# Attention norms of the tail laid out by tile instead of by head block, and computed in one place

**Profile.** One profiled execution on the slowest core, in us unless ns is written; L12 is line 12 of the kernel. 1 busy time (PEld: TensorE's weight loads), 2 busy tenths in 40 slices (PEclk: granted clock), 3 DMA queues, 4 the chain that ended last, 5 costly groups with the idle time before them and its releaser, 6 DMA issues. The chain is left out here.

```text
span 4100.8 us, 77112 instructions
## 1 busy us (share of the span) xinstructions
PE 3756.8 (92%) x20508; PEld 3133.7 (76%) x20508; DVE 2520.2 (61%) x7400; ACT 2113.2 (52%) x5215; POOL 1188.9 (29%) x1524
## 2 busy tenths in 40 slices
PE   3699999999849999999999699999996999999997
PEld 1599999999739999999999666666664677777775
DVE  9644454445475555555555477777774767777675
ACT  0466666666424444444454366666662444444442
POOL 0333330000132222222222233333332444444442
PEclk9899999999869999999999899999997999999998
DMA  1133332323312222222222233333334333333331
GB/s 63 57 106 116 114 116 106 116 113 116 114 46 86 85 85 86 86 85 86 86 86 85 87 99 101 102 102 102 100 97 134 103 113 108 127 102 115 110 103 39
DMA packets 224349, 398.12 MB, mean 97 GB/s; under 512 B 32794, under 2 KB 114842, under 8 KB 224314
## 3 DMA queue, kind: packets, MB, share of 16 engines
q1 hardware_dynamic: 177306, 271.66, 19.6%
q10 hardware_dynamic: 25184, 84.56, 5.2%
q0 software_dynamic: 21824, 41.50, 3.4%
HBM read 253.23 MB, written 167.66 MB: 103 GB/s over the span
## 5 line engine op out<-in xcount | busy, mean ns | idle before, releaser
L1257 PE MATMUL ps_h<-w_next,features_t_parts 128*128 128x346 f32 (+2 forms) x7680 | 1545.6, 347 | 0.0
L1257 PEld LDWEIGHTS ps_h<-w_next,features_t_parts 128*128 128x128 f32 x7680 | 1238.2, 189 | 109.8 <-issue 53.0
L1008 POOL TENSOR_TENSOR features_t_parts<-features_t,features_t_parts 128x512 fp32r<-128x512 f32 x160 | 203.2, 1270 | 1103.1 <-ACT features_t_parts L1073 1103.1
L1066 ACT ACTIVATE features_t<-ps_t,bias_c 128x128 f32<-128x128 f32 x1296 | 370.6, 369 | 281.6 <-PE ps_t L1251 274.8
L707 PE MATMUL ps_h<-w,x_norm_t 128*128 128x346 f32 x2844 | 466.2, 321 | 1.6 <-DVE x_norm_t L628 1.6
L707 PEld LDWEIGHTS ps_h<-w,x_norm_t 128*128 128x128 f32 x2844 | 457.8, 189 | 8.4 <-issue 1.9
L1052 ACT ACTIVATE weights_steep<-ps_b,exponent_shifts 128x64 f32<-128x64 f32 x656 | 215.6, 329 | 460.8 <-DVE exponents L1158 460.8
L1145 DVE TENSOR_REDUCE edge_max<-ps_b 128x4 f32<-128x256 f32 x164 | 69.7, 425 | 462.1 <-PE ps_b L1227 462.1
L1183 DVE SCALAR_TENSOR_TENSOR state<-state,base_scale,ps_a 128x256 f32<-128x256 f32 x648 | 267.4, 474 | 2.5 <-PE ps_a L1243 2.4
L1902 PE MATMUL ps_rot<-g_xn_t,wq 128*128 128x512 f32 x960 | 251.0, 413 | 11.9 <-DMA g_xn_t<-x_norm_t_parts 11.9
L628 DVE TENSOR_TENSOR x_norm_t<-ps_h,x_norm_t 128x512 fp32r<-128x512 f32 x79 | 54.7, 692 | 307.7 <-ACT x_norm_t L559 307.7
(11 more groups left out here) (354 smaller groups left out, 6355.2 us busy)
## 6 DMA issues: line engine op xcount, KB each, us to landing
state<-h_table SPq DMA_DIRECT2D x166, 520.0 KB, 3.5
h_table<-next_rows SPq DMA_DIRECT2D x80, 520.0 KB, 2.7
h_table<-h_rows ACTq DMA_DIRECT2D x79, 520.0 KB, 2.7
g_xn_t<-x_norm_t_parts SPq DMA_DIRECT2D x80, 512.0 KB, 5.7
x_norm_t_parts<-x_norm_t ACTq DMA_DIRECT2D x79, 512.0 KB, 3.4
gnn_out<-next_rows SPq DMA_DIRECT2D x80, 256.0 KB, 2.0
x_rows<-in_x_dram SPq DMA_DIRECT2D x78, 256.0 KB, 2.6
g_x_sum<-in_x_dram SPq DMA_DIRECT2D x39, 512.0 KB, 3.8
```

The costliest lines, as they stand in the source:

```text
L1008: e.tensor_tensor(ft[:, p, 1, D:HC], ff[:, 1, :], ft[:, p, 0, D:HC].bitcast(f32), ALU.subtract).then_inc(S["second_ready"], 1)
L1066: last = e.activation(ff[:, j, b * P:(b + 1) * P], pst[:, b * P:(b + 1) * P], ACT.Relu, bias=bcol[:, 4 * j + b:4 * j + b + 1])
L1257: last = e.matmul(out, ft[:, p, a, k * P:(k + 1) * P], w[:, b, k, c0:c1], start=(k == 0 and n == 0), stop=(k == KH - 1 and n == 2))
```

**Old kernel.**

- median of 3 runs: 4101.18 us
- profiled execution: 4102.41 us, its span 4100.8 us
- granted TensorE clock, mean: 0.967
- PE busy: 3756.8 us (92%)
- DVE busy: 2520.2 us (61%)
- ACT busy: 2113.2 us (52%)
- POOL busy: 1188.9 us (29%)
- the tail's rounds: from about 3128 us to the end
- PE's idle time before the norm matmuls (L1927) in the tail: 37.1 us

**Reference program.**

```python
q, k, v = (qkv[0], qkv[1], qkv[2])          # 8 heads of 64 channels
q = jax.nn.elu(q) + 1.0
k = jax.nn.elu(k) + 1.0
kv = jnp.einsum('bhnd,bhne->bhde', k, v)
k_sum = jnp.sum(k, axis=2)
out = jnp.einsum('bhnd,bhde->bhne', q, kv)
normalizer = jnp.einsum('bhnd,bhd->bhn', q, k_sum)
out = out / (normalizer[..., None] + EPS_NORM)
out = out @ out_w.T + out_b
```

**Change tried.** Each tile of 128 nodes gets 32 rows of the PSUM bank, and in them the eight heads twice (rows 0 to 7 and 8 to 15), summed over the four channel blocks. The norms are then 128 x 128 and not 128 x 512, and are written as four diagonal blocks of a 128 x 512 matrix that is zero elsewhere. The matrices of ones that place and spread them are rebuilt for the new rows. VectorE's three pieces of the norm work, which stood apart in its round, become one piece at the place of the first.

```diff
-    lows = sb("low_rows_stage", [P, 8])
+    lows = sb("low_rows_stage", [P, GT * 8])
...
-        for r in (0, 2):
-            c.link(e.affine_select(out=by_head, in_=by_head, compare_op=ALU.not_equal, fill=1.0, base=-r,
-                                   pattern=[[-32, KD], [-1, 2], [0, 64]], channel_multiplier=1))
-        low_by_head = lows[:, :].rearrange("p (k g) -> p k g", k=KD)
-        c.link(e.affine_select(out=low_by_head, ...
+        for j in range(GT):
+            for r in (0, 8):
+                c.link(e.affine_select(out=by_head, in_=by_head, compare_op=ALU.not_equal, fill=1.0, base=-32 * j - r,
+                                       pattern=[[-2, KD], [-1, 2], [0, 64]], channel_multiplier=1))
+        c.link(e.affine_select(out=lows[:, :].rearrange("p (j h) -> p j h", j=GT), ...
...
         for k in range(KD):
-            for r in (0, 2):
+            for r in (2 * k, 2 * k + 8):
                 c.mark(e.tensor_scalar(T["ks"][:, k, r:r + 2], bm[:, 0:P:64], K["kv"][:, k, P:P + 1], None, ALU.mult))
...
-    rn = K["kv"][:, :, :].rearrange("p k d -> p (k d)")[:, 0:D]
-    rh, rs = sb("g_norm_high", [P, GN], f32r), sb("g_norm_parts", [P, GN], f32r)
+    rn = sb("g_norm", [P, P])
+    rh, rs = sb("g_norm_high", [P, P], f32r), sb("g_norm_parts", [P, GN], f32r)
...
+        cb.mark(e.memset(rs[:, :].bitcast(f32), 0.0))
...
-        def norms_taken(r):
+        def norms(r):
             e.wait_ge(S["m_done"], r + 1)
-            e.tensor_scalar(rn[:, :], psc[:, :], 1e-8, None, ALU.add).then_inc(S["m_taken"], 1)
-        def norms_inverted(r):
+            e.tensor_scalar(rn[:, :], psc[:, 0:P], 1e-8, None, ALU.add).then_inc(S["m_taken"], 1)
             e.wait_ge(S["m_taken"], r + 1)
             cr.link(e.reciprocal(rn[:, :], rn[:, :]))
-        def norms_parts(r):
             cr.link(e.tensor_copy(rh[:, :], rn[:, :]))
-            e.scalar_tensor_tensor(rs[:, :], rh[:, :].bitcast(f32), T["part"][:, 0:1], rn[:, :], ALU.mult, ALU.add)\
-             .then_inc(S["rs_ready"], 1)
+            for j in range(GT):
+                rows = slice(32 * j, 32 * j + 32)
+                e.scalar_tensor_tensor(rs[rows, j * P:(j + 1) * P], rh[rows, :].bitcast(f32), T["part"][rows, 0:1], rn[rows, :],
+                                       ALU.mult, ALU.add).then_inc(S["rs_ready"], 1)
...
             if a:
-                norms_taken(r)
+                norms(r)
...
             if b:
                 summed(u, 1 - p, 1)
-            if a:
-                norms_inverted(r)
...
                 e.scalar_tensor_tensor(n3[:, :], mv[:, :, 0], -1.0, r3[:, :], ALU.mult, ALU.mult).then_inc(S["zs_ready"], 1)
-            if a:
-                norms_parts(r)
...
             for k in range(KD):
                 e.wait_ge(S["q_ready"], r * KD + k + 1 + KD)
-                last = e.matmul(psc[32 * k:32 * k + 32, :], T["ks"][:, k, :], qf[:, k, :], start=True, stop=True)
+                for j in range(GT):
+                    last = e.matmul(psc[32 * j:32 * j + 32, 0:P], T["ks"][:, k, :], qf[:, k, j * P:(j + 1) * P],
+                                    start=(k == 0), stop=(k == KD - 1))
...
-            e.wait_ge(S["rs_ready"], r)
+            e.wait_ge(S["rs_ready"], r * GT)
```

More of the change, by code:

```diff
@@ L1401, in _ @@
         by_head = heads[:, :].rearrange("p (k g c) -> p k g c", k=KD, g=2)
-        for r in (0, 2):
-            c.link(e.affine_select(out=by_head, in_=by_head, compare_op=ALU.not_equal, fill=1.0, base=-r,
-                                   pattern=[[-32, KD], [-1, 2], [0, 64]], channel_multiplier=1))
-        low_by_head = lows[:, :].rearrange("p (k g) -> p k g", k=KD)
-        c.link(e.affine_select(out=low_by_head, in_=low_by_head, compare_op=ALU.not_equal, fill=-1.0, base=-2,
-                               pattern=[[-32, KD], [-1, 2]], channel_multiplier=1))
+        for j in range(GT):
+            for r in (0, 8):
+                c.link(e.affine_select(out=by_head, in_=by_head, compare_op=ALU.not_equal, fill=1.0, base=-32 * j - r,
+                                       pattern=[[-2, KD], [-1, 2], [0, 64]], channel_multiplier=1))
+        c.link(e.affine_select(out=lows[:, :].rearrange("p (j h) -> p j h", j=GT), in_=lows[:, :].rearrange("p (j h) -> p j h", j=GT),
+                               compare_op=ALU.not_equal, fill=-1.0, base=-8, pattern=[[-32, GT], [-1, 8]], channel_multiplier=1))
         e.engine_nop().then_inc(mask, 1)
@@ L1775, in body @@
             at = (lambda n: n) if isinstance(r, int) else e.snap
-            ca.base, cb.base, cr.base = at((r - 1) * STEPS_A), at((r - 2) * STEPS_B + 2), at(r * STEPS_R)
+            ca.base, cb.base, cr.base = at((r - 1) * STEPS_A), at((r - 2) * STEPS_B + 3), at(r * STEPS_R)
             ca.n = cb.n = cr.n = 0
```

**Forecast.** TensorE was taken to pace the tail's rounds except at their ends, where waits on VectorE do. Gains of 38, 3 and 5, and 5 us, less setup under 2 and a few for waits and clock, gave about 45: 4056 us, range 4040 to 4080.

**Effect.** Faster: a run takes 1.1% less time than it did.

| | before | after |
|---|---|---|
| median, 4 runs each | 4100.23 us | 4054.10 us (4053.78 to 4055.49) |
| ratio, 95% interval | | 0.9888 (0.9874 to 0.9903) |
| span of the profiled execution | 4100.8 us | 4052.4 us |
| granted TensorE clock, mean | 0.967 | 0.972 |
| DVE busy | 2520.2 us | 2473.2 us |

The kernel is 1.1% faster, 46.1 us by the medians and 48.4 us by the two spans. Up to the first query matmul of the tail the two traces are 0.15 us apart (3128.58 and 3128.43 us), and behind the last turning matmuls they are equal again (40.5 us in both), so the tail's rounds made the difference.

What follows compares the result with a forecast made beforehand.

Steps and rivals of the forecast that it cites:

- the round's end: End of each tail round: reciprocal and norm step gone, results paced by expert matmuls; 2.1 us a round, 18 rounds, 38 us.
- Measure: Measuring matmuls as 32 passes of 128 columns: four tiles in four column groups may overlap, giving 0.3 us a round, 5 us.
- The forecast's rival of 298 ns for each pass: Measuring matmuls: short passes don't overlap, measure takes 9.5 us, 140 us lost over twenty rounds, near 4195 us; slower given 0.04.
- the milder one: Measuring matmuls at the pipelined rate of eight turns in 1.03 us: 1.6 us a round lost, about 4083 us; slower given 0.04.
- Delay in the middle of the round: VectorE's 2.5 us norm piece delays gate copy, hidden products, second sum, but fits before last mix matmuls: none or a few tenths.
- Clock: Whole kernel: a few us off the gain for tighter waits and a lower granted clock.
- First two rounds: Tail's first two rounds, which have no results to write: save 3 and 5 us.
- Setup: Extra selects of the setup: cost under 2 us.

**Why the prediction was right in its time, and where its terms were off.**

The time was forecast as 4056 us and measured as 4054.1; the gain as 45 us, and it was 46.1. The largest term, the round's end, was right in its mechanism and its size. The others were off, one of them in its sign, and they nearly cancelled; that the total came within 2 us is in part luck.

**The main cause is the width of VectorE's norm work.** Before, a reciprocal over 128 x 512 took 3.35 us, and with it and a 1.15 us split on its way VectorE reached the four expert results 0.4 us after TensorE had finished all expert matmuls. The norm matmuls need the banks of those results, so TensorE stood still for 1.3 us and then followed VectorE's 0.6 us steps. Over 128 x 128 the reciprocal takes 0.95 us. With the narrow norms and VectorE's pieces left in their old places the kernel took 4057.7 us (ratio 0.9895), nearly the whole gain: the round's end was 3.33 us instead of 4.82, and the shorter measure gave 0.6 us more. With the wide norms moved to the new place the kernel took 4123.2 us (ratio 1.0051), slower than before: the round's end fell to 2.68 us, but the gate matmuls waited 1.98 us for VectorE in each round, and another 1.7 us went to the lower clock behind that wait. So the width carries the gain, and the new place keeps its gain only where the work is narrow.

**Round's end: forecast 2.1 us a round less, measured 2.14** (4.82 to 2.68 us from the last expert group to the turning matmuls), 38 us in 18 rounds. This step was right: the last result starts as soon as its expert matmuls are done.

**Measure (the matmuls that multiply the queries by the key sums): forecast 0.3 us a round less, measured 0.63** (2.48 to 1.85 us). The direction was right and the size half. What follows the last feature fell from 1.0 to 0.43 us. The forecast named the four column groups as what could overlap; with the matmuls of the kernel before cut into as many pieces within one column group the measure stayed at 2.48 us, which leaves the groups as the reason. The Trainium skill, "TensorE: Matmul & The Clock Gate", under "Part 3: Packing small matmuls — row/col tiling", says that matmuls at different tile positions run at the same time in the array; this case's trace agrees, with 0.43 us for eight passes over four groups against 1.0 us for the same columns in one. The forecast's rival of 298 ns for each pass, one after the other, fails on the same rows: a pass lasts 281 ns in the mean, but sixteen are through in 0.65 us. The duration of one record is no price where records overlap. By the forecast's own terms this rival and the milder one (1.6 us a round) also come out later than the 4195 and 4083 us that it gave them: without the 5 us gained by the measure, and with 140 or 32 us lost, they are 4201 and 4093 us.

**Delay in the middle of the round: forecast none or a few tenths, measured 0.72 us** (6.08 to 6.80 us from the gate matmuls to the first expert matmul), 13 us in 18 rounds. This term was mis-sized, and it is the largest miss. VectorE's norm work in one piece takes 3.0 us there (3515.50 to 3518.53) and not 2.5. Half of that are its four splits into a high and a low part: one of 32 x 128 costs 0.34 us, with 0.37 from one to the next, so that the four take 1.47 us where the one of 128 x 512 took 1.15. The gate copy, the first and the second sum then come late, and the third and fourth mix matmuls wait for the banks that these sums free. With the epsilon left where it was and the reciprocal and splits between the second and third sum instead, this stretch was 6.08 us again, the round's end stayed at 2.67, rounds fell from 43.97 to 43.28 us, and the kernel took 4042.0 us. That shows both the loss and that it belonged to the place.

**Clock: a few us lost, for tighter waits and a lower granted clock, were forecast; 6.6 us were gained.** This step went the wrong way, and the forecast gave no row for it. Before, seven rounds' ends were followed by a stretch at the lower of the two levels (granted 0.62 in the mean from 3604 to 3608 us, behind 1.3 us of idle time), and 18 rounds lost 6.9 us against 18 of 46.01. About 1 us of that lies at the start of the first round, outside the seven. After, the 18 rounds hold no stretch at the lower level, and TensorE no longer idles at their ends. The kernel before with four unused matmuls in the idle time of each full round kept the upper level from 3240 to 4020 us, had rounds of 46.0 us there and took 4095.8 us instead of 4101.5 (ratio 0.9985, 0.9976 to 0.9995): faster with more work. Its 18 rounds took 829.1 us instead of 835.05, so 5.9 of the 6.6 us are shown to hang on the idle time. The Trainium skill, on the same page under "A second HAM failure mode: psum-queue depth-cycling", tells of TensorE idling for short moments between groups of matmuls, often enough that its clock falls and recovers again and again; this case's trace agrees, with its seven falls behind 1.0 to 1.6 us of idle time.

**First two rounds: forecast 3 and 5 us less, measured 1.8 and 3.7.** The gain of the first was cut short by a load: the query matmuls of the second group waited 0.99 us for their inputs. In the second, 1.4 us went to a wait for ScalarE's shifts (L1708), ahead of the turning matmuls.

**Setup: forecast under 2 us lost, measured none.** The six more selects keep GpSimd for 4.7 us more, and TensorE's turning of the masked matrix waits 3.2 us for VectorE behind them (0.8 us before, for ScalarE), but the first query matmul starts at 3128.43 and not 3128.58 us, because it waits for its loads in either kernel (11.8 and 11.9 us).

By the rounds: 2.14 + 0.63 - 0.72 is 2.05 us, and 2.04 was measured. Times 18 this is 36.7 us. With 6.6 us for the clock and 5.7 for the start it is 49.0, and less 0.6 us in the round behind them 48.4 us, as by the spans.

**What to carry to other kernels.**

Where two engines hand banks to each other round by round, look at what the other engine does ahead of the hand-over: a slow operation there counts in full, even one that has nothing to do with the bank. Before moving such work, make it narrower, by a layout that lays more of it side by side in the partitions; then try its place, since the narrow work cost about 0.7 us a round in two of the three arrangements tried and nothing in the third. Where TensorE is idle for about a microsecond in every round, look at the granted clock right behind the gap as well: here, filling the gaps with unused matmuls, which made no step of the round shorter, made the kernel 5.7 us faster.

**What the runs showed of the hardware.**

- A split of 32 x 128 on VectorE took 0.34 us where GpSimd was idle; the four of a round took 1.47 us there and 2.23 us where GpSimd was shifting rows at the same time (3532.36 to 3534.02 us in the kernel with the narrow norms in the old places). The Trainium skill, "VectorE: DVE Perf Modes", under "Two Vector instructions with no wait between them", says that the second SBUF read interface is shared with GpSimd, and a split reads two such tensors. These rows agree with it, and so does the wide split of 128 x 512: it took 1.15 us beside GpSimd's shifts in the kernel before, and 0.75 us where it was moved to a stretch in which GpSimd was idle (3502.82 us in the kernel with the wide norms at the new place). No run here took GpSimd's work away alone.
- The reciprocal took 3353 ns for 512 columns and 953 ns for 128; from these two an estimate is 6.25 ns for each column and 0.15 us besides.
- Cutting a matmul of 512 columns into four within one column group cost no time at the upper clock, but the kernel as a whole was 0.17% slower (4107.6 us), in rounds that lost more to the lower clock. Why the clock falls at some rounds' ends and not at others, and why these losses were larger, was not settled.
- TensorE's clock fell behind idle times of 1.0 to 1.6 us in seven of the 18 full rounds of the kernel before, and behind a wait of 1.98 us in every one of the kernel with the wide norms at the new place; no fall began in the full rounds of the kernels in which no gap of 0.7 us or more was left.
